# A vision block on eight cores: the FFN bias preset in PSUM by VectorE, the output product in three fp16 products, and a new start

## The chip, the cores and the metric

One Trainium2 chip; the program runs on its 8 NeuronCores, each on half of one of four images, without any exchange between them. The time is that of the slowest core, in device microseconds. Each core has TensorE (matmuls into PSUM), VectorE, ScalarE, GpSimd and SyncE, which here only issues loads and stores.

## The reference

x has shape (4, 64, 64, 64): four images of 64x64 positions with 64 channels. With 256 features, 16 heads of 16, and 1024 hidden features:

```python
y = depthwise_conv3x3(x) + conv_b            # 64 channels
y = gelu(y @ proj_w.T + proj_b)              # 256 features
h = y * rsqrt(mean(y*y) + 1e-4) * norm_w     # the tower's token
q, k, v = heads(ln(h) @ Wq + bq), ...        # q and k: softmax over the 16 features of a head
att = (q @ (k.T @ v)) / (q . sum(k)) + q
h = h + att @ Wo + bo
f = layer_norm(ln(h), ln1_g, ln1_b) @ ternary(w1).T + b1
f = layer_norm(gelu(f), ln2_g, ln2_b) @ ternary(w2).T + b2
return h + f
```

The sums over k and v run over all 4096 tokens of an image, so each core computes keys and values for the whole image and queries, attention and FFN for its own half, 2048 tokens.

## The kernel before, in words

Tokens lie on partitions in tiles of 128. A group is four tiles: a = 0 to 7 for the keys (two tiles of the core's own half, two of the other), m = 0 to 3 for the core's own blocks of 512 tokens. Units i = 0 to 7 are softmaxes of keys, 8 to 11 those of the queries.

Convolution (lines 272 and 1347): block 0 has all nine taps on VectorE, block 1 all nine on TensorE as products with diagonal matrices (built by ScalarE from `ident`, line 719), blocks 2 to 4 have six taps on VectorE and three on TensorE; `PE_TAPS` says so. Line 288 projects to 256 features and adds a bias row that comes from the convolution's bias (lines 264 and 1565). ScalarE takes the Gelu and its squares (732, 737), GpSimd multiplies by norm_w into z (1061), VectorE takes statistics, epsilons and variance of z (1368 to 1393), GpSimd the power -0.5 (1069), ScalarE writes the normed tile (746). Then come transposes (307), the split of the transposed tile in a high and a low fp16 part (755 on ScalarE, 1395 on VectorE), logits in three fp16 products (314), the softmax (top and shift on VectorE, exponential on ScalarE, sums on VectorE, product with the reciprocal on GpSimd, 1402 to 1425 and 1090), and the fp32 product of keys and tokens (332), which fills one bank over all eight groups.

For a block m of 512 tokens: `attend` (399) and `divide` (1501), `add_q` on GpSimd (1110), `transpose_y` (411), ScalarE copies the transposed tile as fp32 (781), `output_product` (419), `add_h` on VectorE (1509), whose other input is z times its rms, made by `weigh_h` on GpSimd (1082). After a norm on GpSimd (1130) the tile is split in high and low fp16 parts; `up` (440) makes eight tiles of 128x512 in two PSUM banks in turn, ScalarE takes Gelu and squares (799, 811), TensorE transposes (453), ScalarE and VectorE split again (818, 1542), and `down` (460) sums two fp16 products per tile into the other two banks. `center_out` and `scale_out` (1552, 1558) end a block, and SyncE stores it.

Biases are added by TensorE: a product of `unit_rows` with a matrix whose few filled rows hold the bias as high and low parts. In `up` and `output_product`:

```python
mm(ps[:], unit_rows[:], b1_rows[:, n], start=False, stop=True).then_inc(S["f1_done"], 1)
ins = mm(psK[j][:, u * D:(u + 1) * D], unit_rows[:], out_bias[:], start=False, stop=True, skip_group_check=True)
```

The b1 row is made by lines 347, 1459, 793 and 1547, the bo row by 1574. Since `up` ends a tile by itself, it waits only for the Gelu of the tile two before it (`need(pe, S[free], count)`).

The order of the work is written out by hand, per engine, as a list of calls (TensorE from 483, ScalarE 827, GpSimd 1202, VectorE 1590). Each engine runs its list in order, and waits on semaphores inside the calls. SyncE's list (lines 231 to 250) loads the columns (taps and scales) first, then x in four pieces with proj, the bias row and norm_w between them, then the weights, and w1 and w2 last. GpSimd first makes all constants (1166), and `ident`'s users wait for the last of them (`consts`).

Of the kernel before, what the change touches and what calls it, by code (L numbers as in the profile page):

```python
# [16 lines left out]
F16 = mybir.dt.float16  # L17
ALU = mybir.AluOpType
# [18 lines left out]
B1ROWS = (64, 96)  # L37
# [6 lines left out]
def vit_block(nc, x, cols_in, proj_in, rows_in_, bc_in, wqk_in, last_in, wv_in, wo_in, b1_in, w1_in, w2_in, out):  # L44
# [18 lines left out]
    with ctx:  # L63
# [15 lines left out]
        wo = sb("wo", [P, KH, D])  # L79
        w1T = sb("w1T", [P, KH, HID], F16)  # L80
# [3 lines left out]
        out_bias = sb("out_bias", [P, D], F16)  # L84
# [11 lines left out]
        b1f = sb("b1f", [P, HID])  # L96
        b1_rows = sb("b1_rows", [P, HID], F16)
# [4 lines left out]
        lnb16 = sb("lnb16", [P, KH, 2, P], F16)  # L102
# [55 lines left out]
        qT, yT = (sb(n, [P, KH, TOK]) for n in ("qT", "yT"))  # L158
# [4 lines left out]
        def bank(name):  # L163
# [7 lines left out]
        names = """x_in0 x_in1 x_in2 x_in3 cols_in proj_in rows_in norm_in bo_in b2_in b1_in wqk_in wvo_in w12_in columns_ready consts const_step prep_step biases weights_ready wqk_centred wv_centred wqk_high  # L171
            bias_cols_done conv_bias_done diag_done taps_done conv_copied conv_step proj_done gelu_done ssq_done z_done normA_step epsA_done varA_done rstdA_done rms_done shiftA_done tot_out xn_done
            xT_done xThi_done xTlo_done logit_done max_done shift_done exp_done hsum_done rs_done k_done q_done m_done
            abs_done tot_done compared w16_done vec_ready rows_done rows_out b1sum_done b1_added b1_split b1_folded spread_done folded
            m_out mT_done mT_out ctx_done ksums_ready kv_ready
            hw_done out_bias_ready qT_done qT_out qc_done rden_done num_done y_done yT_done yT_out wo_done h2_done normB_step
# [28 lines left out]

        def last_load(pair):
            return next(i for i, r in enumerate(XCH) if r >= 2 * GR * (pair + 1) + 2)
# [9 lines left out]
        with nc.Block() as block:  # L217

            @block.sync
            def _(sp):  # L220
# [40 lines left out]
            def _(pe):  # L261
                mm, tr = nc.tensor.matmul, nc.tensor.transpose

# [43 lines left out]
                def transpose_x(a, h, free, count):  # L307
                    pe.wait_ge(S["xn_done"], a + 1)
# [33 lines left out]

# [4 lines left out]
                def fold_b1(j, free, count):  # L347
# [4 lines left out]
                    for i, (h, k) in enumerate(parts):  # L352
                        ins = mm(psP[j][:], lnb16[:, h, k, :], w1T[:, h, j * HALF:(j + 1) * HALF], start=(i == 0), stop=(i == len(parts) - 1))
# [1599 lines left out]
```

## Time and profile before

| | us |
|---|---|
| median of 3 runs (lowest, highest) | 252.45 (251.85, 252.75) |
| the profiled execution's own time | 252.29 |
| its span, on its slowest core (core 4) | 250.6 |
| spans of the eight cores | 248.0 to 250.6 |
| busy TensorE, VectorE, ScalarE, GpSimd | 220.9, 184.6, 153.2, 126.3 |
| granted TensorE clock, mean over the span by core | 0.959 to 0.986 |

All rows are of core 4; the other cores' stages agree with its within about 2 us. A busy time counts matmuls up to their modelled end, so that the difference of two start times in the chain says better than a mean duration what a matmul costs. In a row of a group, "idle before" is how long the engine had nothing to do just ahead of such instructions, and behind the arrow stands what ended it. A line of a table or chain with "x4" is four records; an fp32 matmul has two.

### The profile page before, as it was taken

The page shows a single profiled execution, that of the slowest core. Times are in us where ns is not written, and L with a number is a line of the kernel's source. Part 1 is how long each engine was busy: PE and PEld are TensorE (multiplying, and loading weights), DVE is VectorE, ACT ScalarE, POOL GpSimd, SP SyncE. Part 2 cuts the span into 40 slices and gives each one's busy share as a digit, 9 for nine tenths or more (in the row PEclk, how much of TensorE's full clock was granted, in tenths as well). Part 3 has the DMA queues.
Part 4 walks back from the last instruction along what each step waited for, and adds up shares of the span by engine and source line. Part 5 has one row for each costly group of instructions (what it writes and reads, how often), then busy time and mean ns, then how long its engine had stood idle before and what let it go on. Part 6 is the DMA issues. An engine that isn't in the chain of part 4 may idle for free. (4 is left out here: it accounts for less than half of the span.)

```text
span 250.6 us, 4229 instructions; the slowest of 8 cores (248.0 to 250.6 us)
## 1 busy us (share of the span) xinstructions
PE 220.9 (88%) x1434; PEld 165.7 (66%) x1434; DVE 184.6 (74%) x405; ACT 153.2 (61%) x350; POOL 126.3 (50%) x160
## 2 busy tenths in 40 slices
PE   0798388586989999999989989999999999999990
PEld 0653246355867887887778866679677767768780
DVE  0718999979999999998989987274447733744485
ACT  2446389959989561200433156697589497887850
POOL 6029385625686596946651889704620570034040
PEclk9999889779999999999999999999999999999998
DMA  5990000000000000000000000000002000101013
GB/s 105 322 374 14 0 5 0 1 0 0 3 0 4 1 0 3 0 0 0 3 0 3 1 0 0 3 0 0 3 1 84 3 0 0 46 0 46 1 67 101
DMA packets 4255, 7.47 MB, mean 30 GB/s; under 512 B 517, under 2 KB 2952, under 8 KB 3978
## 3 DMA queue, kind: packets, MB, share of 16 engines
q1 hardware_dynamic: 4234, 7.21, 8.8%
q8 instruction: 11, 0.18, 0.3%
q14 instruction: 10, 0.08, 0.1%
HBM read 5.11 MB, written 2.10 MB: 29 GB/s over the span
## 5 line engine op out<-in xcount | busy, mean ns | idle before, releaser
L1544 DVE SCALAR_TENSOR_TENSOR e_keys<-psX,g2c,xs 128x512 f16<-128x512 f32 x32 | 23.8, 748 | 23.9 <-ACT xs L821 23.7
L450 PE MATMUL psP<-w1T,xs 128*128 128x512 f16 x128 | 32.9, 379 | 0.0
L337 PE MATMUL psM<-xs,e_keys 128*128 128x256 f32 x128 | 30.4, 384 | 1.7 <-POOL e_keys L1098 1.7
L467 PE MATMUL psM<-w2T,xs 128*128 128x256 f16 x128 | 29.5, 273 | 0.0
L328 PE MATMUL psK<-wqk_hi,xT_hi 128*128 128x256 f16 x96 | 26.7, 278 | 3.2 <-DVE xT_lo L1397 2.9
L467 PE MATMUL psM<-w2T,e_keys 128*128 128x256 f16 x128 | 29.5, 272 | 0.0
L337 PEld LDWEIGHTS psM<-xs,e_keys 128*128 128x128 f32 x128 | 23.3, 190 | 6.4 <-POOL e_keys L1098 3.7
L328 PE MATMUL psK<-wqk_hi,xT_lo 128*128 128x256 f16 x96 | 26.8, 279 | 0.0
L328 PE MATMUL psK<-wqk_lo,xT_hi 128*128 128x256 f16 x96 | 26.7, 279 | 0.0
L821 ACT ACTIVATE xs<-psX,g2c 128x512 f16<-128x512 f32 x32 | 21.7, 683 | 7.0 <-PE psX L457 7.0
L808 ACT ACTIVATE late<-psP,gelu_scale 128x512 f32<-128x512 f32 x32 | 21.8, 683 | 6.4 <-PE psP L451 6.2
L1098 POOL TENSOR_TENSOR e_keys<-e_keys,rs 128x512 f32<-128x512 f32 x16 | 19.6, 1240 | 10.0 <-DVE rs L1425 10.0
L283 PE MATMUL psM<-xpad,q_all 128*128 128x256 f32 (+1 forms) x36 | 16.4, 603 | 7.5 <-DMA xpad<-in_x 7.5
L815 ACT ACTIVATE gjunk<-late 128x512 f16<-128x512 f32 x32 | 20.0, 626 | 0.2
L457 PE MATMUL psX<-ident,late 128*128 128x128 f32 x128 | 19.1, 273 | 0.0
L450 PEld LDWEIGHTS psP<-w1T,xs 128*128 128x128 f16 x128 | 12.4, 98 | 10.0 <-DVE xs L1539 0.2
L1128 POOL TENSOR_TENSOR y<-xs,bc 128x1024 f32<-128x1024 f32 x4 | 9.4, 2358 | 18.4 <-DMA out<-y 18.3
L1067 POOL TENSOR_TENSOR z_own<-y,bc 128x512 f32<-128x512 f32 x8 | 10.6, 1327 | 16.0 <-ACT y L735 16.0
L1405 DVE TENSOR_REDUCE mx<-psK 128x32 f32<-128x512 f32 x24 | 16.0, 671 | 2.2 <-PE psK L328 2.2
L457 PEld LDWEIGHTS psX<-ident,late 128*128 128x128 f32 x128 | 15.3, 141 | 3.1 <-issue 0.5
L1366 DVE SCALAR_TENSOR_TENSOR conv<-xpad,cols,conv 128x512 f32<-128x512 f32 (+1 forms) x23 | 16.6, 722 | 0.2
L427 PE MATMUL psK<-wo,yT 128*128 128x256 f32 x64 | 16.0, 381 | 0.0
(166 smaller groups left out, 539.2 us busy)
## 6 DMA issues: line engine op xcount, KB each, us to landing
late<-in_w SPq DMA_DIRECT2D x2, 1024.0 KB, 9.4
out<-y SPq DMA_DIRECT2D x6, 256.0 KB, 2.1
xpad<-in_x SPq DMA_DIRECT2D x3, 264.0 KB, 6.5
late<-in_wqk SPq DMA_DIRECT2D x1, 512.0 KB, 6.9
out<-y SPq DMA_DIRECT2D x4, 128.0 KB, 1.8
late<-in_last SPq DMA_DIRECT2D x1, 384.0 KB, 7.9
xpad<-in_x SPq DMA_DIRECT2D x1, 330.0 KB, 6.3
bc<-in_bc SPq DMA_DIRECT2D x2, 128.0 KB, 6.4
```

What stands on the lines that cost most here:

```text
L283: ins = mm(psM[1][:, 0:rows * W].rearrange("p (r w) -> p r w", w=W), diag[:, k, :], xpad[:, first + dy:first + dy + rows, dx:dx + W], star ...
L328: ins = mm(dst, xa[:, a, h, tok], wa[:, h, w], start=(u == 0 and k == 0), stop=(k == len(parts) - 1), skip_group_check=True)
L337: ins = mm(psM[0][:, h * D:(h + 1) * D], e_keys[:, a % ER, t, h * P:(h + 1) * P], xs[:, a % XR, t, :], start=(a == 0 and t == 0 and h == 0 ...
L450: mm(ps[:], xa[:, h, t * P:(t + 1) * P], w1T[:, h, n], start=(k == 0 and xa is x2T_hi[m % 2]), stop=False)
L457: ins = tr(psX[c % 2][:, t * P:(t + 1) * P], g[m % 2][:, t, c * P:(c + 1) * P], ident[:])
L467: ins = mm(psM[t // 2][:, (t % 2) * D:(t % 2 + 1) * D], ga[:, c % HB, t * P:(t + 1) * P], w2T[:, c, :], start=(c == 0 and t % 2 == 0 and g ...
L808: fn(g[m % 2][:, t, half * HALF:(half + 1) * HALF], psP[s % 2][:], ACT.Gelu, scale=gelu_scale[:], accum_out=gsum[:, half, t:t + 1]).then_i ...
L815: fn(gjunk[:, s % 2, :], g[m % 2][:, t, half * HALF:(half + 1) * HALF], ACT.Square, accum_out=gsum[:, 2 + half, t:t + 1]).then_inc(S["sq_d ...
L821: fn(g_hi[:, c % HB, :], psX[c % 2][:], ACT.Copy, scale=g2c[:, c:c + 1]).then_inc(S["ghi_done"], 1)
L1098: tt(e, e, r, ALU.mult).then_inc(done, 1)
L1366: stt(acc, win, cols[:, TAPS + k:TAPS + k + 1], acc, ALU.mult, ALU.add).then_inc(S["conv_step"], 1)
L1544: stt(g_lo[:, c % HB, :], psX[c % 2][:], g2c[:, c:c + 1], g_hi[:, c % HB, :], ALU.mult, ALU.subtract).then_inc(S["glo_done"], 1)
```

## The change

It rewrites these parts, and the four lists of calls:

- `up` writes onto a bank that VectorE has filled with the bias (`preset`); the bias product of TensorE is gone, and with it the b1 row in fp16. b1 is loaded as a broadcast over all partitions.
- `output_product` is six fp16 products per 128 tokens: high y by high wo, high y by low wo, low y by high wo. ScalarE and VectorE make the parts (`take_yT`, `low_y`, `high_wo`, `split_wo`); `add_h` scales back. bo is loaded as a broadcast and added by GpSimd (`add_bo`).
- The epsilons, the negated mean and the split of the scale vectors go from VectorE to GpSimd.
- The folds of the FFN's rows go through another bank (psK1 for psP).
- The loads: x's first piece is SyncE's first load; columns and the bias row are issued by ScalarE.
- The start: `ident` has its own semaphore and is made first; constants that are needed late are made late; 20 products of zeros run on TensorE ahead of the first tap; ScalarE takes a Gelu of a zero at once; `conv_bias` stands behind the second tap, and `project(0)` ahead of the last three taps of block 1.
- z's norm signals each tile by itself; its helpers for GpSimd and VectorE exist, but `NORM_Z = "AAAA"` and the lists call only ScalarE's, as before. `PE_TAPS` is unchanged.

```diff
+WARM = 20
+YS = 16.0
+NORM_Z = "AAAA"
...
-                load(cols[:], cols_in, "cols_in")
                 load_x(0)
                 load(proj[:], proj_in, "proj_in")
-                load(brow[0:1, :], rows_in_, "rows_in")
...
-                for part in (0, 32):
-                    load(bo_bc[part:part + 1, :], bc_in[:, D:2 * D], "bo_in")
+                load(bo_bc, broadcast(1), "bo_in")
...
-                for part in B1ROWS:
-                    load(b1f[part:part + 1, :], b1_in, "b1_in")
+                load(b1_bc[:], b1_in.to_broadcast([P, HID]), "b1_in")
...
+                def warm_up():
+                    pe.wait_ge(S["zeros_done"], 1)
+                    for _ in range(WARM):
+                        mm(psX[1][:, 0:D], zeros[:, 0:P], zeros[:], start=True, stop=True)
...
                 def output_product(m, j, free, count):
                     if j == 0:
                         pe.wait_ge(S["yT_out"], 2 * m + 2)
+                        pe.wait_ge(S["wolo_done"], 1)
                     need(pe, S[free], count)
-                    need(pe, S["out_bias_ready"], 1 - m)
...
-                        for h in range(KH):
-                            mm(psK[j][:, u * D:(u + 1) * D], yT[:, h, t * P:(t + 1) * P], wo[:, h, :],
-                               start=(u == 0 and h == 0), stop=False, skip_group_check=True)
-                        ins = mm(psK[j][:, u * D:(u + 1) * D], unit_rows[:], out_bias[:], start=False, stop=True, skip_group_check=True)
+                        parts = [(h, ya, wa) for h in range(KH) for ya, wa in ((yT_hi, wo_hi), (yT_hi, wo_lo), (yT_lo, wo_hi))]
+                        for k, (h, ya, wa) in enumerate(parts):
+                            ins = mm(psK[j][:, u * D:(u + 1) * D], ya[:, h, t * P:(t + 1) * P], wa[:, h, :],
+                                     start=(u == 0 and k == 0), stop=(k == len(parts) - 1), skip_group_check=True)
...
-                def up(m, s, free, count):
+                def up(m, s):
...
-                        pe.wait_ge(S["b1_folded"], 1)
-                    need(pe, S[free], count)
+                    pe.wait_ge(S["preset_done"], 2 * T * m + s + 1)
...
-                    mm(ps[:], unit_rows[:], b1_rows[:, n], start=False, stop=True).then_inc(S["f1_done"], 1)
+                    ins.then_inc(S["f1_done"], 1)
...
+                def load_columns():
+                    act.dma_start(cols[:], cols_in).then_inc(S["cols_in"], 16)
+                    act.dma_start(brow[0:1, :], rows_in_).then_inc(S["rows_in"], 16)
+
+                def early_gelu():
+                    act.wait_ge(S["zeros_done"], 1)
+                    fn(early[:], zeros[:, 0:1], ACT.Gelu)
...
                     act.wait_ge(S["cols_in"], 16)
-                    act.wait_ge(S["consts"], 1)
+                    act.wait_ge(S["ident_done"], 1)
...
-                    fn(yT[:, h, :], psX[h][:], ACT.Copy).then_inc(S["yT_out"], 1)
+                    fn(yT_hi[:, h, :], psX[h][:], ACT.Copy, scale=YS).then_inc(S["yThi_done"], 1)
...
+                def add_bo(a):
+                    if a == 0:
+                        pool.wait_ge(S["bo_in"], 16)
+                    pool.wait_ge(S["hw_done"], a + 1)
+                    part = z_own[:, 2 * a:2 * a + 2, :]
+                    tt(part, part, bo_bc.unsqueeze(1).to_broadcast([P, 2, D]), ALU.add).then_inc(S["hb_done"], 1)
...
+                def preset(m, s, free, count):
+                    if m == 0:
+                        dve.wait_ge(S["b1_added"], 2)
+                    need(dve, S[free], count)
+                    half = s // T
+                    copy(psP[s % 2][:], b1_bc[:, half * HALF:(half + 1) * HALF]).then_inc(S["preset_done"], 1)
...
+                def low_y(m, h):
+                    if h == 0:
+                        need(dve, S["wo_done"], 2 * m)
+                    dve.wait_ge(S["yThi_done"], 2 * m + h + 1)
+                    stt(yT_lo[:, h, :], psX[h][:], YS, yT_hi[:, h, :], ALU.mult, ALU.subtract).then_inc(S["yT_out"], 1)
```

In the lists, each `preset` waits for `g_done` of the tile two before (`preset(1, 0, "g_done", 7)`). Much else is in another place: ScalarE reads w1 and w2 for their mean magnitudes behind group 2 and in group 3 (before: behind group 4), VectorE's comparisons with them come earlier too, and unit 11 of the queries comes behind the output product of block 0: its exponential now stands directly ahead of the first Gelu of the FFN.

## Rows read from the trace of the kernel before

**Rows 1.** Stretches of the span: busy us of each engine, granted clock, DMA share, GB/s.

```profile
0.00:20.03 20.03, 12.36 (x40) 7.72 (x40) 5.82 (x17) 8.47 (x24) 6.98 (x28) 1.00 0.79 255
20.03:60.00 39.97, 28.12 (x158) 17.09 (x159) 38.08 (x97) 30.15 (x75) 23.88 (x24) 0.87 0.00 1
60.00:162.07 102.07, 97.54 (x641) 78.53 (x640) 91.53 (x191) 50.77 (x97) 71.86 (x66) 1.00 0.00 1
162.07:244.95 82.88, 82.85 (x597) 62.41 (x597) 45.91 (x94) 63.85 (x156) 23.58 (x44) 1.00 0.06 20
244.95:250.60 5.65, 0.00 (x0) 0.00 (x0) 3.24 (x8) 0.00 (x0) 0.00 (x0) 0.80 0.28 93
```

**Rows 2.** Chain that ended last, 162 to 245 us: start, us, what.

```profile
165.55 0.86 PE psP L450 x4
166.41 0.22 PE psP L451
...
194.66 0.86 PE psK L427 x4
195.53 0.11 PE psK L429
```

**Rows 3.** Timeline of 0 to 20 us: start, us, engine, line, what.

```profile
1.23 0.42 SPq L222 DMA_DIRECT2D xpad<-in_x  x1
...
5.00 1.28 ACT L722 ACT_TABLE_LOAD   x1 [5.00 <-POOL sel L1196]
...
7.52 5.86 PE L283 MATMUL psM<-xpad,q_all 128*128 128x256 f32 x14 [7.52 <-DMA xpad<-in_x]
...
12.09 0.39 DVE L1568 MEMSET unit_rows<- 1x128 f16 x2
...
14.67 0.41 DVE L1570 TENSOR_SCALAR proj_bias<-psK 1x256 f16<-1x256 f32 x1 [2.19 <-PE psK L270]
...
16.13 1.28 ACT L735 ACT_TABLE_LOAD   x1
...
17.43 1.08 ACT L735 ACTIVATE y<-psP 128x512 f32<-128x512 f32 x2
...
20.03 0.75 DVE L1361 SCALAR_TENSOR_TENSOR conv<-xpad,cols,psM 128x512 f32<-128x512 f32 x1 [4.06 <-PE psM L283]
```

**Rows 4.** Groups of VectorE, by form: busy us, mean ns, idle before; then line 1439 alone.

```profile
L1544 DVE SCALAR_TENSOR_TENSOR e_keys<-psX,g2c,xs 128x512 f16<-128x512 f32 x32 | 23.8, 748 | 23.9 <-ACT xs L821 23.7
...
L1555 DVE SCALAR_TENSOR_TENSOR late<-g2w_bc,smF,psM 128x256 f32<-128x256 f32 x16 | 6.9, 475 | 4.7 <-PE psM L467 4.7
...
L1374 DVE BATCH_NORM_STATS2 stA<-z_own 128x6 f32<-128x256 f32 x16 | 5.9, 409 | 0.0
...
L1380 DVE TENSOR_SCALAR smA<-ssq 128x4 f32<-128x4 f32 x8 | 5.6, 696 | 0.0
...
L1579 DVE SCALAR_TENSOR_TENSOR out_bias<-bc,out_bias 1x256 f16<-1x256 f32 x1 | 1.4, 1370 | 0.0
...
L1550 DVE TENSOR_TENSOR b_rows<-b1f,b_rows 1x1024 f16<-1x1024 f32 x1 | 1.3, 1261 | 0.1
L1381 DVE TENSOR_SCALAR smA<-ssq 128x4 f32<-128x4 f32 x8 | 1.3, 157 | 0.0
...
L1363 DVE TENSOR_SCALAR conv<-xpad,cols 128x256 f32<-128x256 f32 x1 | 0.4, 352 | 7.6 <-DMA xpad<-in_x 7.6
...
L1439 DVE TENSOR_SCALAR late<-late,tern x2: 1180/1666/2153, 69.3 to 99.9; 128x2048 f16<-128x2048 f32 x2
```

**Rows 5.** Groups of GpSimd; then line 1088 alone: ns min/median/max.

```profile
L1067 POOL TENSOR_TENSOR z_own<-y,bc 128x512 f32<-128x512 f32 x8 | 10.6, 1327 | 16.0 <-ACT y L735 16.0
...
L1088 POOL TENSOR_TENSOR z_own<-z_own,rms x8: 1034/1038/3087, 91.6 to 160.4; 128x512 f32<-128x512 f32 x8
```

**Rows 6.** Timeline near 112 us: VectorE's ternary operation and a product of GpSimd.

```profile
112.17 2.82 DVE L1443 SCALAR_TENSOR_TENSOR w2T<-late,tern 128x2048 f16<-128x2048 f32 x1
...
112.80 3.09 POOL L1088 TENSOR_TENSOR z_own<-z_own,rms 128x512 f32<-128x512 f32 x1
```

More of the change, by code:

```diff
@@ L101, in vit_block @@
         vec16 = sb("vec16", [P, NC, 4], F16)
-        lnb16 = sb("lnb16", [P, KH, 2, P], F16)
+        lnb16 = sb("lnb16", [P, KH, 2], F16)
+        zeros = sb("zeros", [P, D], F16)
+        early = sb("early", [P, 1])
+        vecs = sb("vecs", [P, 2 * NC + KH])
         fold_rows = sb("fold_rows", [4, D])
@@ L1167, in constants @@
                     step = S["const_step"]
+                    nc.gpsimd.memset(zeros[:], 0.0).then_inc(S["zeros_done"], 1)
                     nc.gpsimd.memset(ident[:], 0.0).then_inc(step, 1)
-                    nc.gpsimd.memset(mask[:], 1.0).then_inc(step, 1)
+                    pool.wait_ge(step, 1)
+                    nc.gpsimd.affine_select(out=ident[:], in_=ident[:], compare_op=ALU.not_equal, fill=1.0, base=0,
+                                            pattern=[[-1, P]], channel_multiplier=1).then_inc(S["ident_done"], 1)
@@ L1175, in constants, with late_constants @@
-                    nc.gpsimd.memset(ones[:], 1.0).then_inc(step, 1)
+                    pool.wait_ge(step, 5)
+                    for at in (0, 32):
+                        nc.gpsimd.memset(two_rows[:, at:at + 1], 1.0).then_inc(step, 1)
+                    nc.gpsimd.memset(mask[:], 1.0).then_inc(step, 1)
                     nc.gpsimd.memset(xs[:, :, :, D - 1:D], XS).then_inc(step, 1)
+                    nc.gpsimd.memset(mhalf[:], -0.5).then_inc(S["consts"], 1)
+                def late_constants():
+                    step = S["const_step"]
+                    m = mask[:].rearrange("p (b i) -> p b i", i=HD)
@@ L1251, in _ @@
                 normalise(4, 1)
+                add_bo(0)
                 weigh_h(1)
@@ L1643, in _ @@
-                gather_z(3)
-                convolve(4, 3)
-                shift(0, 1)
-                top(1, 0)
-                epsilons(4)
-                variance_z(3)
+                convolve(4, 4)
+                under(0)
+                top(1, 0)
+                convolve(4, 5)
+                shift(1, 0)
+                top(1, 1)
+                low_xT(2, 0)
+                shift(1, 1)
+                low_xT(2, 1)
+                ternary(0)
+                head_sums(0)
+                invert_sums(0)
@@ L1702, in _ @@
                 invert_sums(3)
+                stats_z(7, 0)
+                stats_z(7, 1)
+                gather_z(7)
                 low_xT(6, 0)
+                variance_z(7)
                 top(5, 0)
+                low_xT(6, 1)
+                shift(5, 0)
+                top(5, 1)
                 head_sums(4)
-                top(5, 1)
-                low_xT(6, 1)
+                shift(5, 1)
                 invert_sums(4)
-                shift(5, 0)
-                shift(5, 1)
-                ternary(0)
+                top(6, 0)
+                norm_columns()
                 low_xT(7, 0)
-                top(6, 0)
-                head_sums(5)
+                low_xT(7, 1)
                 shift(6, 0)
                 top(6, 1)
-                low_xT(7, 1)
+                head_sums(5)
                 shift(6, 1)
                 invert_sums(5)
-                under(1)
                 top(7, 0)
@@ L1757, in _ @@
                 divide(0, 3)
+                head_sums(10)
+                fold_rows_out()
+                invert_den(1, 0)
                 add_b1(0)
+                divide(1, 0)
+                low_y(0, 0)
+                invert_den(1, 1)
+                invert_den(1, 2)
+                divide(1, 1)
+                low_y(0, 1)
+                divide(1, 2)
+                invert_den(1, 3)
+                invert_sums(10)
+                divide(1, 3)
+                add_b1(1)
+                add_h(0, 0)
@@ L1799, in _ @@
+                divide(2, 2)
+                divide(2, 3)
                 gather_h2(1)
+                low_g(0, 1)
                 variance_h2(1)
+                preset(0, 6, "g_done", 5)
+                low_g(0, 2)
+                head_sums(11)
+                preset(0, 7, "g_done", 6)
+                low_y(2, 0)
+                low_y(2, 1)
+                preset(1, 0, "g_done", 7)
+                invert_sums(11)
+                low_x2(1, 0)
+                low_x2(1, 1)
+                preset(1, 1, "g_done", 8)
```

974 lines of the change are left out of this document (488 added, 486 removed).

## Prediction

> **What bounds the kernel now.** First the five stretches of the span [rows 1]. Up to 20 us the DMA engines are the busiest part. From 20 to 60 us VectorE is busy 38.1 of 40.0 us, ScalarE 30.2 and TensorE 28.1 at a mean granted clock of 0.87. From 60 to 162 us TensorE (97.5) and VectorE (91.5 of 102.1) are both nearly full. From 162.07 to 244.95 TensorE is busy for 82.85 of 82.88 us, VectorE for 45.9 and ScalarE for 63.9. The last 5.65 us are VectorE and stores. Second, the chain that ended last [rows 2]: it runs through TensorE alone from 162 to 245 us, so in that stage a matmul taken away is time, as long as nothing else is late. The rows of the chain give true issue times: four fp16 products of 512 columns 0.86 us, the bias product behind them 0.22, two fp32 products of 256 columns (four records) 0.86, the fp16 bias product of 256 columns 0.11.
>
> Third, the start [rows 3]. x is the second load on SyncE's queue and is issued at 1.23 us; TensorE and VectorE begin at 7.5. Then VectorE waits 2.19 us for the bias product of TensorE, ScalarE waits and loads its Gelu table at 16.13, the first Gelu begins at 17.43, and VectorE waits another 4.06 us, until 20.03, for the taps of pair 0.
>
> **Part by part.** Two phrases of the title move nothing: the three taps per block on TensorE and z's norm on ScalarE are in the kernel before already (its norm's only caller is ScalarE). What is left:
>
> *FFN bias.* 32 bias products go: 32 x 0.216 = 6.9 us of TensorE. 32 copies of 128x512 from SBUF into PSUM come on VectorE. The trace has no such copy. Lower end: a one-source operation on 2048 columns in SBUF took 1180 ns at its fastest, 0.58 ns a column, so 0.30 us for 512. Upper end: the two-source operation on 512 columns with one in PSUM, 0.748 us [rows 4]. I take 0.62: the one-source tap of 256 columns took 0.352, and 256 more columns cost 0.27 (748 less 475 ns). So 19.8 us of VectorE (9.6 to 23.9). The Trainium skill, "VectorE: DVE Perf Modes", section "Why PSUM operands drop a tier", says that with an operand in PSUM and fp32 data the doubled rate is not to be had; by that rule the lower end falls away and the copy costs 512 columns at one a cycle. No row here has a copy into PSUM.
>
> *Output product.* Per 128 tokens: from 0.86 + 0.11 to six fp16 products of 0.109, 0.65 [rows 2]. Saved: 0.32 x 16 = 5.1 us of TensorE. Added: eight low halves of y on VectorE at 0.748 = 6.0 us, one split of wo, an operation of 512 columns on each of ScalarE and VectorE (0.75 or less, in the third stretch, where ScalarE is half idle [rows 1]), and bo added by GpSimd, 8 operations of 128x512 with one broadcast input. For these the nearest row is 1.33 us [rows 5], so 10.6 us; between the 1.04 of an undisturbed product and the 3.09 of a blocked one the whole is 8 to 25 us. GpSimd is busy 71.9 of 102 us in the third stretch [rows 1]; a block's addition of the output product waits for its two, but all but the last stand in GpSimd's queue well ahead of that product. I cost it at nothing; if that cover is gone, each late group delays its norm by about 1.3 us, 5 us in all.
>
> *Epsilons, negated means and vector splits to GpSimd.* The first of the two epsilon operations has only four columns, but took 696 ns on average, and its twin behind it 157 [rows 4]. Eight pairs leave VectorE: 6.8 us, of which 4.3 is waiting. In [rows 6] the same is seen the other way: a GpSimd product that began 0.63 us into VectorE's ternary operation took 3.09 us, where the median of its eight is 1.04 [rows 5]. On GpSimd each pair costs about 0.4 us and stands before the power, which waits for it through VectorE: the chain of a group gets two hops longer, beside work that has slack. The Trainium skill, "SBUF — State Buffer", section "Who interferes with whom", has the rule: an exclusive lock on a port pair shared by the two, held for the whole instruction. The trace agrees: 3.09 against 1.04 us. The rule also speaks against this change, since bo's eight operations are new holders of that lock; it would raise them toward the upper end above. The bias chain for wo's product goes too: 1.37 us for its last step and some 0.55 for the two before. So do the splits of the b1 row (1.26 us for the low half, and two row additions).
>
> *Start.* x goes first on SyncE's queue (1.23 to 0.79 us: -0.44), the columns come by ScalarE's queue. The identity is ready some 3 us before all other constants, so ScalarE, which waited for GpSimd until 5.00, has its diagonals done before x lands. Its queue gets two loads ahead of them, about 0.4 us each as on SyncE's, while it would sit idle. Twenty products of zeros run on TensorE before x is there. The first seven taps (14 records) took 5.86 us, 0.84 each, where the same 256 fp32 columns take 0.43 in [rows 2]: half rate, 1.2 GHz. With the products of zeros ahead of them they may run at 2.4. The bias product goes before tap 2 and is long done when VectorE's nine taps end at 12.09 - 0.5 = 11.6. The bias work behind them is the memsets (0.39) and three operations like that of 0.41 at 14.67, without the wait 1.7 us: 13.3. The bias products of the projection take 4 x 0.11 and a hop or two, so the first Gelu begins at about 14.0 instead of 17.43: its table is there. The last three taps of block 1 (3 x 0.43), their copy (0.4) and three taps of twice the columns for pair 0 (3 x 0.86) end near 18.5: VectorE's second wait ends 1.5 us earlier, and it has done group 0's four statistics (0.41 each in [rows 4], 1.5 by their starts) inside it. So VectorE is 3.0 us ahead at 20 us.
>
> *Loads.* bo and b1 become broadcasts (128 and 512 KB). They stand before w1 and w2, which land some 2.5 us later at the 255 GB/s of the first stretch. They were in before 20 us (the share of the DMA engines is 0.00 behind it [rows 1]), and ScalarE reads w1 only behind the squares of groups 0 to 2. SyncE issues one load fewer ahead of x and four fewer in all. Nothing.
>
> **Sum.** 20 to 60 us: VectorE loses five epsilon pairs (5 x 0.85 = 4.3) and 1.9 of bo. If it alone bounds the stage, it ends 3.0 + 6.2 = 9.2 us earlier; if ScalarE, TensorE's half-clock stretches or GpSimd's answers bound it, only the 3.0 stay. I take 5.5. From 60 to 162 us: 10 of the 16 output products and 5 of the 32 bias products of up have their starts there, 3.2 + 1.1 = 4.3; VectorE loses three epsilon pairs (2.6), the b1 rows and the vector splits (1.26 for the dearest of some ten, by estimate 5 in all) and gets 5 copies (3.1), 6 low halves (4.5) and a split (0.7): even. I take 3.5. From 162 on: 6 x 0.32 + 27 x 0.216 = 7.8 us of TensorE, 82.9 to 75. VectorE then has 45.9 + 27 x 0.62 + 1.5 = 64.1 us of work in it, ScalarE 63.9: both at 85% behind a TensorE that should not wait. In-order queues that full lose some: I take 5.0 instead of 7.8. What is late next is the copy into the bank, and before it the exponential of unit 11, which now stands directly ahead of the first Gelu of the FFN with a table load between them. The end, 5.65 us, stays. Sum: 5.5 + 3.5 + 5.0 = 14.0 us. The profiled execution took 252.29 us for a span of 250.6, 0.16 under the median of 252.45 of the three runs; 252.4 - 14.0 = **238.4 us**.
>
> **Rivals.**
> *All of it comes through.* 9.2 + 4.3 + 7.8 = 21.3: 231 us. For it: VectorE's 95% in the second stretch and every step of the order written anew. Against: TensorE stood idle for 4.5 us in the third stretch, full as it was [rows 1].
> *VectorE becomes the bound of the FFN.* At 0.748 a copy, and with two blocks sharing its queue, it has 67.6 us of work plus head-of-line waits (it waited 23.7 us for ScalarE's high halves [rows 4]; those waits are harmless only while it has time to spare). Then the last stage keeps its 82.9 us and the gain is 3.0 to 9.0: 243 to 249, worked as 246.
> *Slower: the product waits for its copy.* Each up product now waits for the copy, and the copy for the Gelu two tiles before; behind a waiting copy stand the low halves that TensorE needs as well. If each of 32 waits costs 0.44 us, 14 us are gone; at 0.7 (a copy queued behind one 0.748 us low half) it is 252.4 - 14.0 + 22 = 260. Against: round the loop it is Gelu 0.54 (two of 512 columns took 1.08 [rows 3]), copy 0.62, product 0.86, some 2.2 us with the hops for each of two banks, 1.1 per tile, where TensorE's own work gives 75/32 = 2.3.
> *The words hold, the time stays.* Only where the losses happen to equal the gains.
>
> **Numbers.** Forecast 0.56; all of it 0.10; VectorE as the bound 0.21; slower 0.10; no change 0.03. The measurement tells about 0.3% from no change. Faster 0.87, within 0.3% 0.03, slower 0.10. The range takes in the first three cases: 231 to 250 us, leaving out what is beyond 250 and the lowest tail, under 2 in 10.
>
> **What the profile after would show.** Right: the first Gelu near 14 us and no table load in front of it; copies at 0.6 to 0.65 us; VectorE 80 to 90% busy from the first up product on, TensorE with 2 to 4 us of waits there, on those copies; stage lengths near 54, 98.5 and 78. Wrong: copies of 0.3 us (then the VectorE case falls), waits of TensorE on VectorE over 8 us in the last stage, GpSimd's bo as releaser of the addition, or a first Gelu at 14 us with the stage still ending at 60, which would mean that ScalarE or the clock bounds it: ScalarE would then show no idle time there.

## The result, and the profile after

The kernel after takes **237.38 us** (median of 4 runs, 236.90 to 238.14), the kernel before in the same sitting 252.30 (251.85 to 252.75): a ratio of 0.941, with a 95% interval of 0.938 to 0.944. The forecast was 238.4, in a range of 231 to 250. The sum was 1 us off, but two of its terms missed by 3 to 4 us each, on opposite sides: that the total came so close is luck.

The profiled execution took 237.49 us for a span of 235.8 on its slowest core, core 6; all rows of after are of that core. First the page: busy times, and the 40 slices.

```profile
PE 210.7 (89%) x1438; PEld 162.0 (69%) x1438; DVE 200.1 (85%) x408; ACT 150.5 (64%) x349; POOL 142.4 (60%) x197
...
PE   7994598696799999999999999999998999999990
```

TensorE lost 10.2 us of work, VectorE and GpSimd gained 15.5 and 16.1. The next windows are cut at two landmarks that every kernel of this study has: VectorE's first operation that takes up TensorE's three taps from PSUM ("pair 1" below and in the expectations, "pair 0" in the prediction; 20.03 us in before, 20.32 here) and `take_m`, VectorE's copy of the product of keys and tokens (118.99 in before). The third row runs from there to TensorE's last product; columns as in [rows 1]. The stretch of before is the first row, those of after follow.

```profile
118.99:244.92 125.93, 123.47 (x864) 93.23 (x862) 80.33 (x173) 83.80 (x191) 53.87 (x74) 1.00 0.04 14
```

```profile
20.32:60.00 39.68, 30.52 (x166) 19.77 (x166) 36.38 (x69) 31.54 (x80) 28.21 (x39) 0.83 0.13 48
60.00:116.35 56.35, 54.62 (x358) 46.30 (x359) 53.98 (x104) 30.90 (x58) 45.40 (x51) 1.00 0.00 1
116.35:230.00 113.65, 110.23 (x844) 86.63 (x842) 97.54 (x207) 80.61 (x188) 58.11 (x78) 1.00 0.04 13
```

Up to `take_m` the kernel gained 2.6 us (118.99 to 116.35; 3.0 on the mean of the eight cores, 117.6 to 114.6), behind it 12.3 (125.9 to 113.7); the end, 5.65 us, became 5.77. Behind `take_m` TensorE's busy time fell by 13.2 us, and its idle time rose from 2.5 to 3.4.

VectorE's and GpSimd's groups that answer to [rows 4, 5], by form:

```profile
L1523 DVE COPY psP<-b_bc 128x512 f32<-128x512 f32 x32 | 21.6, 686 | 1.8 <-ACT late L819 1.7
L1608 DVE SCALAR_TENSOR_TENSOR e_keys<-psX,g2c,xs 128x512 f16<-128x512 f32 x32 | 23.5, 742 | 8.6 <-ACT xs L832 8.6
L1571 DVE SCALAR_TENSOR_TENSOR yT_lo<-psX,yT_hi 128x512 f16<-128x512 f32 x8 | 5.4, 682 | 0.1
L1432 DVE SCALAR_TENSOR_TENSOR conv<-xpad,cols,conv 128x512 f32<-128x512 f32 x15 | 14.8, 986 | 0.1
L1453 DVE SCALAR_TENSOR_TENSOR smA<-mvA,smA 128x4 f32<-128x4 f32 x8 | 3.4, 426 | 3.5 <-POOL smA L1089 3.5
...
L1118 POOL TENSOR_TENSOR z_own<-z_own,bc 128x512 f32<-128x512 f32 x8 | 10.1, 1267 | 0.0
```

The copy into PSUM takes 686 ns. VectorE's wait for ScalarE's high halves fell from 23.7 to 8.6 us: presets fill what was idle time. A part of the chain that ended last shows the one detour that it still makes away from TensorE after 158 us (start, us, what):

```profile
172.17 0.88 PE psP L460 x4
173.07 0.45 ACT late L819
...
174.46 0.75 DVE e_keys L1608
...
175.50 0.59 DVE psP L1523
176.30 1.03 POOL smB L1153
...
179.89 1.42 DVE y L1621
181.31 0.68 DVE yT_lo L1571
182.12 0.63 PE psX L468 x4
182.75 1.31 PE psK L440 x12
```

From 182 to 230 us it is TensorE alone, 0.86 per `up` tile without a bias product, and 1.31 for twelve products of 0.109. The detour passes VectorE's queue, with a preset and a low half of y in it. TensorE waits for that low half, by the same 0.8 us on each of the eight cores:

```profile
PE psX L468 <- DVE yT_lo L1571: 0.8, 1, 0.8
```

The start: VectorE's, GpSimd's and ScalarE's timelines. Each answers to a line of [rows 3].

```profile
4.52 0.35 DVE L1429 TENSOR_SCALAR conv<-xpad,cols 128x256 f32<-128x256 f32 x1 [4.52 <-DMA cols<-in_cols]
...
19.03 1.25 DVE L1453 SCALAR_TENSOR_TENSOR smA<-mvA,smA 128x4 f32<-128x4 f32 x1 [3.47 <-POOL smA L1089]
20.32 0.75 DVE L1427 SCALAR_TENSOR_TENSOR conv<-xpad,cols,psM 128x512 f32<-128x512 f32 x1
```

```profile
17.13 1.26 POOL L1139 TENSOR_TENSOR late<-late 128x512 f32<-128x512 f32 x1 [2.77 <-DMA late<-in_last]
18.48 0.19 POOL L1088 TENSOR_SCALAR smA<-ssq 128x4 f32<-128x4 f32 x1
18.73 0.19 POOL L1089 TENSOR_SCALAR smA<-ssq 128x4 f32<-128x4 f32 x1
```

```profile
11.20 1.09 ACT L755 ACTIVATE y<-psP 128x512 f32<-128x512 f32 x2 [3.76 <-PE psP L316]
...
20.30 1.06 ACT L840 ACTIVATE wqk_hi<-late 128x1024 f16<-128x1024 f32 x1 [5.61 <-POOL late L1139]
```

The first Gelu is 6.2 us earlier than before, and VectorE at pair 1 is 0.3 us *later*. In between stands a short line on GpSimd: the epsilons of group 0 (0.19 us each) came behind `centre_weights(0)`, which waited for a load (`in_last`) until 17.13, and VectorE waited 3.47 us for them.

These are the slowest core of either kernel, and that load lands at very different times on different cores. Core by core (us from the issue of `in_last` to its landing; start of pair 1; "freed" is the kernel of the second trial below, in its longer sitting):

| core | 0 | 1 | 2 | 3 | 4 | 5 | 6 | 7 |
|---|---|---|---|---|---|---|---|---|
| in_last, before | 7.6 | 13.1 | 9.0 | 10.2 | 7.9 | 12.0 | 12.2 | 12.4 |
| in_last, after | 12.6 | 12.6 | 11.4 | 11.2 | 8.2 | 11.8 | 13.5 | 10.7 |
| in_last, freed | 13.0 | 12.0 | 8.2 | 12.1 | 11.0 | 11.1 | 8.2 | 11.7 |
| pair 1, before | 18.30 | 19.60 | 19.31 | 18.36 | 20.03 | 19.39 | 18.96 | 18.68 |
| pair 1, after | 19.39 | 19.45 | 18.29 | 18.00 | 17.80 | 18.64 | 20.32 | 17.51 |
| pair 1, freed | 16.60 | 15.83 | 16.27 | 16.58 | 16.45 | 16.25 | 16.53 | 16.05 |

In after, pair 1 starts 3.2 us behind the start of `centre_weights(0)` on every core, and the core on which the load lands last is the slowest. On the mean of the cores pair 1 is 0.4 us ahead of before (18.7 for 19.1), not behind; either way nearly all of the lead of the first Gelu (11.3 for 16.5 on the mean) is gone.

### The profile page after: what moved, and what is told of

It is laid out like the page before. It is cut to its first block and busy times, and to the rows that moved or that the text cites. A ratio compares the mean times of both kernels' runs of the same rounds, so it can differ in the third digit from the quotient of the medians.

```text
span 235.8 us, 4292 instructions; the slowest of 8 cores (233.0 to 235.8 us)
## 1 busy us (share of the span) xinstructions
PE 210.7 (89%) x1438; PEld 162.0 (69%) x1438; DVE 200.1 (85%) x408; ACT 150.5 (64%) x349; POOL 142.4 (60%) x197
## 3 DMA queue, kind: packets, MB, share of 16 engines
q1 hardware_dynamic: 4368, 7.84, 11.7%
## 5 line engine op out<-in xcount | busy, mean ns | idle before, releaser
L460 PE MATMUL psP<-w1T,xs 128*128 128x512 f16 x128 | 32.3, 379 | 0.5 <-DVE xs L1603 0.5
L349 PE MATMUL psM<-xs,e_keys 128*128 128x256 f32 x128 | 29.8, 382 | 1.2 <-POOL e_keys L1134 1.2
L340 PE MATMUL psK<-wqk_hi,xT_lo 128*128 128x256 f16 x96 | 26.2, 273 | 0.0
L1523 DVE COPY psP<-b_bc 128x512 f32<-128x512 f32 x32 | 21.6, 686 | 1.8 <-ACT late L819 1.7
L1149 POOL TENSOR_TENSOR xs<-xs,q_all 128x512 f32<-128x512 f32 x8 | 10.2, 1271 | 17.7 <-DVE xs L1564 17.7
L1134 POOL TENSOR_TENSOR e_keys<-e_keys,rs 128x512 f32<-128x512 f32 x16 | 16.6, 1056 | 5.1 <-DVE rs L1491 5.0
L295 PE MATMUL psM<-xpad,q_all 128*128 128x256 f32 (+1 forms) x36 | 15.5, 566 | 4.4 <-issue 4.1
L468 PE MATMUL psX<-ident,late 128*128 128x128 f32 x128 | 18.5, 273 | 0.8 <-DVE yT_lo L1571 0.8
L460 PEld LDWEIGHTS psP<-w1T,xs 128*128 128x128 f16 x128 | 12.2, 98 | 10.0 <-DVE xs L1603 0.8
L1432 DVE SCALAR_TENSOR_TENSOR conv<-xpad,cols,conv 128x512 f32<-128x512 f32 (+1 forms) x23 | 18.7, 812 | 0.4
L1084 POOL TENSOR_TENSOR z_own<-y,bc 128x512 f32<-128x512 f32 x8 | 11.2, 1396 | 7.6 <-ACT y L755 7.6
## 6 DMA issues: line engine op xcount, KB each, us to landing
late<-in_w SPq DMA_DIRECT2D x2, 1024.0 KB, 11.8
bc<-in_bc SPq DMA_DIRECT2D x3, 128.0 KB, 11.7
late<-in_last SPq DMA_DIRECT2D x1, 384.0 KB, 13.5
```

The source lines that it names most:

```text
L340: ins = mm(dst, xa[:, a, h, tok], wa[:, h, w], start=(u == 0 and k == 0), stop=(k == len(parts) - 1), skip_group_check=True)
L349: ins = mm(psM[0][:, h * D:(h + 1) * D], e_keys[:, a % ER, t, h * P:(h + 1) * P], xs[:, a % XR, t, :], start=(a == 0 and t == 0 and h == 0 ...
L460: ins = mm(psP[s % 2][:], xa[:, h, t * P:(t + 1) * P], w1T[:, h, n], start=False, stop=(k == len(parts) - 1), skip_group_check=True)
L468: ins = tr(psX[c % 2][:, t * P:(t + 1) * P], g[m % 2][:, t, c * P:(c + 1) * P], ident[:])
L1134: tt(e, e, r, ALU.mult).then_inc(done, 1)
L1432: stt(acc, win, cols[:, TAPS + k:TAPS + k + 1], acc, ALU.mult, ALU.add).then_inc(S["conv_step"], 1)
```

## The experiments

Theory 1: from `take_m` on TensorE's own work sets the time and what was saved there came through; the lead of the start was lost behind that load. Rivals: the new order of the lists did it, not the arithmetic (2); VectorE is a bound beside TensorE (3); the stage from 20 to 80 us gives any lead back (4). For each experiment I give the median, its difference to the 237.38 of after, and, because `take_m` comes up to 3 us apart from core to core, the length from `take_m` to TensorE's last product on the slowest core of its profile. Over the eight cores this length varies by 0.04 us in before (125.94 to 125.98), and in after from 113.65, on the slowest core, to 114.5. Five other profiles of kernels that leave that part alone give 113.65 three times, 113.98 and 114.11 (the last and one of the first are the same kernel). So a length of 113.1 or less differs from after, although the medians hardly tell.

**FFN bias back on TensorE, first form.**

```diff
-                    pe.wait_ge(S["preset_done"], 2 * T * m + s + 1)
+                    need(pe, S["g_done"], 2 * T * m + s - 1)
...
+                    mm(psP[s % 2][:], unit_rows[:], b1_16[:, n], start=False, stop=True).then_inc(S["f1_done"], 1)
...
-                preset(0, 0, "b1_added", 1)
+                split_b1()
```

> The kernel after, with the FFN's bias added by TensorE again: 32 products of 512 columns with the bias in fp16 (high and low row), no preset by VectorE. Theory 1 (from the middle of the kernel on, TensorE's own work sets the time, so what is saved there comes through): TensorE has 32 x 0.216 = 6.9 us more to do, VectorE 32 x 0.686 = 22 us less; time 243 to 245, with TensorE at over 99% from 156 us on. Theory 2 (the gain came from the new order of the lists and the start, not from the arithmetic): 237 to 239. Theory 3 (VectorE, 85% busy, is a bound of the FFN beside TensorE, so the presets cost something of their own, as the low halves of y did): 240 to 242.5.

247.22 us (246.84 to 247.52), 9.8 over after: above every theory's range. It adds something of its own, `split_b1`, two operations of VectorE that write the fp16 rows in the place of `wo` (an earlier form, with a tile of their own, did not fit into SBUF and gave no time). VectorE's timeline, and GpSimd's beside it:

```profile
138.85 2.80 DVE L1521 TENSOR_SCALAR wo<-b_bc 128x1024 f16<-128x1024 f32 x1
141.69 1.21 DVE L1522 SCALAR_TENSOR_TENSOR wo<-b_bc,wo 1x1024 f16<-1x1024 f32 x1
...
143.54 1.40 DVE L1602 SCALAR_TENSOR_TENSOR xs<-psX,g1c,xs 128x512 f16<-128x512 f32 x2
```

```profile
138.75 2.36 POOL L1165 TENSOR_TENSOR y<-xs,bc 128x1024 f32<-128x1024 f32 x1
```

TensorE's waits name who is late behind it (total, times, longest):

```profile
PE psP L462 <- DVE xs L1602: 3.7, 1, 3.7
```

So this run doesn't price the bias: 3.7 of its 9.8 us are that wait. The second form makes the rows on ScalarE, which is mostly idle at that point:

```diff
+                def half_b1():
+                    act.wait_ge(S["b1_added"], 2)
+                    act.wait_ge(S["wolo_done"], 1)
+                    fn(b1_16[:], b1_bc[:], ACT.Copy, scale=BROW / 2).then_inc(S["b1_split"], 1)
```

> As the trial with the FFN's bias on TensorE, whose 247.2 us held a wait of 3.7 us of up's first product behind VectorE's split of the bias row; here ScalarE makes the bias rows in one operation (this leaves out the low part of the fp16 bias), and VectorE has neither the split nor the presets. Theory 1 (what TensorE's own work saves comes through): 237.4 + 6.9 = 244.3 (243.3 to 245.2), the wait gone. Theory 3 (VectorE beside it): 240 to 242.5. If it stays at 246 to 247.5, the extra 2.9 us were not that wait, but a cost of the bias products beyond 0.216 each.

241.85 us (241.10 to 242.16), +4.5; length 118.72, +5.1. TensorE's busy time is up by 6.2, its idle time down from 3.4 to 2.3:

```profile
115.01:233.73 118.72, 116.47 (x876) 90.16 (x874) 79.18 (x175) 81.81 (x189) 58.13 (x78) 1.00 0.04 12
```

Inside theory 3's range, under theory 1's: of 6.9 us of TensorE by the sum, 6.2 show in its busy time and 5.1 in the length. The 1.2 us between are waits of after that are gone: the 0.8 for the low half of y, and 0.4 of a wait for GpSimd.

**The output product in fp32 again.**

```diff
-                        parts = [(h, ya, wa) for h in range(KH) for ya, wa in ((yT_hi, wo_hi), (yT_hi, wo_lo), (yT_lo, wo_hi))]
+                        for h in range(KH):
+                            ins = mm(psK[j][:, u * D:(u + 1) * D], yT[:, h, t * P:(t + 1) * P], wo[:, h, :],
...
-                low_y(0, 0)
```

> The kernel after, with the output product as two fp32 products per 128 tokens again (bo stays with GpSimd; the eight low halves of y, and the split of wo, go). Theory 1: 16 x (0.86 - 0.65) = 3.4 us more of TensorE, 6 us less of VectorE: 240.8 us (240 to 241.5). Theory 2 (order, not arithmetic): 237 to 238. Theory 3 (VectorE co-bound): 238 to 239.5, as VectorE's low halves are gone.

238.54 us (238.27 to 239.06): +1.1; length 114.93, +1.3, at 3.0 more of busy time:

```profile
115.96:230.89 114.93, 113.18 (x812) 89.15 (x810) 93.76 (x199) 80.82 (x188) 57.71 (x78) 1.00 0.04 13
```

Theory 3's range again. Without the low half of y the path from y to its output product is one step of VectorE shorter, and waits of TensorE go with it: the 0.8 us for that half, 0.5 at the first `up` product and 0.3 at an output product. That pays back 1.7 of the 3.0 us that the slower product costs.

**Both undone.**

> The kernel after with both pieces of TensorE's arithmetic undone: bias products in up (rows made by ScalarE; this leaves out the low part of the fp16 bias) and the fp32 output product. Alone they cost 4.5 and 1.1 us, where TensorE's own work grew by 6.9 and 3.4. In after, TensorE stands idle for 3.4 us between take_m and its last product. Theory A (the two add up as they did alone, each hidden in part behind VectorE's work): 237.4 + 5.6 = 243.0 (242.3 to 243.7), TensorE's idle time there falls below 1 us. Theory B (some 1 to 2 us of waits belong to neither part, so the idle time can be filled only once and together they cost more than alone): TensorE's busy time 110.2 + 9.2 to 10.3, idle 1.5 to 2.5, time 244.3 to 246. If it is below 242, the new order of the lists is worth more than the arithmetic.

244.47 us (244.18 to 245.44), where before took 252.63 in that sitting. The ratio, 0.968 (0.965 to 0.971), against the 0.941 of after makes it +6.8; length 121.06, +7.4, where the two alone give 5.1 and 1.3:

```profile
116.05:237.11 121.06, 119.66 (x844) 92.71 (x842) 75.64 (x167) 81.95 (x189) 57.66 (x78) 1.00 0.04 12
```

Theory B in the time and in the busy time added, 9.4 us; idle are 1.4. The waits of after are shared: alone the two undoings remove 1.2 and 1.7 us of idle time, together 2.0, and the 0.8 us for the low half of y is gone in either. Theory 2, that the order of the lists made the gain and not the arithmetic, falls as it stands: with the new order, but the arithmetic of before in these two places, nearly half of the 14.9 us is gone. But the other 8 us stay: some 3 up to `take_m`, and 4.9 behind it, which are taken apart below. What the order alone is worth there no run shows.

**Half of each preset.**

```diff
-                    copy(psP[s % 2][:], b1_bc[:, half * HALF:(half + 1) * HALF]).then_inc(S["preset_done"], 1)
+                    copy(psP[s % 2][:, 0:D], b1_bc[:, half * HALF:half * HALF + D]).then_inc(S["preset_done"], 1)
```

> The kernel after, with each preset copy over 256 of its 512 columns; this leaves out the FFN's bias (b1) of half the hidden features. VectorE has about 32 x 0.33 = 10 us less. Theory 1 (TensorE's work bounds; the presets are hidden at their full width): 237.4 within 0.5. Theory 3 (VectorE is a bound beside TensorE): 1.5 to 5 us less, 232.5 to 236.

236.49 us (236.24 to 236.88), -0.9; length 113.10 (113.10 to 113.13 over the eight cores), -0.55:

```profile
115.97:229.07 113.10, 109.93 (x844) 86.91 (x842) 90.82 (x207) 80.48 (x188) 58.09 (x78) 1.00 0.04 13
```

The time lies between the two ranges: theory 1 allowed 0.5 us less, theory 3 wanted 1.5 or more. A copy takes 421 ns instead of 686, so VectorE has 8.3 us of copies less (not 10) and is busy for 6.7 less in this stretch. The width of the copies is nearly hidden; VectorE's load as such is no bound, though theory 3's numbers came true twice above.

**No addition of bo by GpSimd.**

> The kernel after without GpSimd's eight additions of bo; this leaves out bo. The recorded prediction costs them at nothing, at 5 us if their cover is gone, and by the contention rival at some more through VectorE. Theory 1 (TensorE's work bounds that stretch): 236.9 to 237.6. Rival (GpSimd, 88% busy from 80 to 116 us, delays the chain of the queries by them, or its work slows VectorE's): 235 to 236.5, with take_m's or the first attend's start 1 us or more earlier.

236.94 us (236.23 to 237.06), -0.4, and the interval of its ratio (0.936 to 0.942) overlaps that of after; length 112.45, -1.2 (112.1 to 112.6 over the eight cores). The median lies in theory 1's range, the length says that there is a price of 1.2 us. The timelines show where it comes from. In after, in the detour:

```profile
179.82 1.27 POOL L1118 TENSOR_TENSOR z_own<-z_own,bc 128x512 f32<-128x512 f32 x1
179.89 1.48 DVE L1621 SCALAR_TENSOR_TENSOR y<-late,smF,y 128x256 f32<-128x256 f32 x1
```

The same operation of VectorE, without the addition of bo:

```profile
178.87 0.77 DVE L1613 SCALAR_TENSOR_TENSOR y<-late,smF,y 128x256 f32<-128x256 f32 x1
```

On all eight cores of after it begins 0.1 us behind the last addition of bo and takes 1.47 to 1.48 us; without the addition it takes 0.48 to 0.77. The low half of y stands behind it in VectorE's queue, and TensorE's wait of 0.8 us for that half is gone in this run. The rival's reason, that GpSimd's work slows VectorE's, is true at this place; its time is not.

**x first, on the kernel before.**

```diff
-                load(cols[:], cols_in, "cols_in")
                 load_x(0)
...
+                act.dma_start(cols[:], cols_in).then_inc(S["cols_in"], 16)
+                act.dma_start(brow[0:1, :], rows_in_).then_inc(S["rows_in"], 16)
```

> The kernel before, with one edit: x's first piece is SyncE's first load, the columns and the bias row are issued by ScalarE. The recorded prediction has 0.44 us for it. If the 3 us by which x landed earlier in the kernel after (4.5 for 7.5 us) come from this edit, x lands near 4.5 here and VectorE's and TensorE's taps begin 2 to 3 us sooner (ScalarE's diagonals, ready after 5.0, then hold TensorE). Theory 1 (start counts through VectorE's second stage): first two-source tap of pair 1 at 17.5 to 19 for 20.03, time 250 to 251.5. Rival (x lands early there only since fewer packets stand before it, or the start is swallowed later): x lands after 6.5 us, or the time is 252.3 within 0.4.

252.12 us, ratio 1.000 (0.998 to 1.001): the rival's time, but not for its first reason, as x did land early. Lines of the timeline of its slowest core:

```profile
4.58 0.35 DVE L1363 TENSOR_SCALAR conv<-xpad,cols 128x256 f32<-128x256 f32 x1 [4.58 <-DMA cols<-in_cols]
...
7.00 2.47 PE L281 MATMUL psM<-xpad,q_all 128*128 128x256 f32 x5 [7.00 <-ACT q_all L722]
...
14.29 0.41 DVE L1570 TENSOR_SCALAR proj_bias<-psK 1x256 f16<-1x256 f32 x1 [4.82 <-PE psK L268]
...
17.05 1.08 ACT L735 ACTIVATE y<-psP 128x512 f32<-128x512 f32 x2
```

VectorE's first tap comes 3 us sooner than on the slowest core of before (4.58 for 7.59), and 1.5 on the mean of the eight cores (4.6 for 6.1). Nothing uses it: TensorE waits for ScalarE's diagonals, as it did until 6.85 on seven cores of before, and VectorE for the bias product behind the taps. The first Gelu moves by 0.38 us here, by 0.1 on the mean.

**Group 0 ahead of the weights, first trial** (on after).

```diff
                 weigh(0, 1)
-                centre_weights(0)
                 epsilons(0)
-                centre_weights(1)
                 power_z(0)
                 mean_z(0)
+                centre_weights(0)
                 weigh(1, 0)
...
                 gelu_y(1, 1)
+                high_weights()
                 square_y(1, 0)
```

> The kernel after, with GpSimd's list changed: the epsilons, power and negated mean of group 0 stand ahead of the centring of the weights, which waits for a load until 17.1 us, and ScalarE's high part of the weights stands behind the Gelu of group 1. Theory 1 (the front's gain was given back behind that load: VectorE waited 3.47 us for the epsilons): VectorE's first tap of pair 1 starts at 16.5 to 17.5 for 20.3, take_m 2 to 3.5 us earlier, time 234 to 235.5. Theory 4 (the stage from 20 to 116 us is bound by something that the start doesn't move, and gives it back): the tap starts at 17, but time 237.0 to 237.8.

VectorE was at pair 1 at 16.89 (3.4 us sooner), and the time is 237.66 us (237.43 to 237.83): theory 4, it seemed. But TensorE's and ScalarE's waits between 20 and 80 us name a new stop:

```profile
PE psP L311 <- ACT psP L763: 6.3, 4, 4.9
```

```profile
ACT wqk_hi L840 <- POOL late L1139: 3.3, 1, 3.3
```

`high_weights` waits on ScalarE for the same load's work, and behind it now stood the squares of group 1, which free the bank that the projection of group 2 needs. At VectorE's comparison with the mean magnitudes (48.92 us in after) the lead was down to 0.7 us.

**Second trial.** ScalarE's `high_weights` goes behind the norms of group 0, and GpSimd's late constants behind group 2's product.

> The kernel after, with epsilons, power and mean of group 0 ahead of GpSimd's centring as in the first trial of this, but now ScalarE's high part of the weights also stands behind the norms of group 0 (in the first trial the squares of group 1 stood behind it, 3.34 us, and the projection of group 2 waited 4.95 us for them), and GpSimd's late constants behind group 2's product. Theory 1 (a lead at the start counts, once nothing gives it back): VectorE is 2 to 3 us ahead at its first tap of pair 1 and still at the magnitudes' comparison (44.1 us in after), time 234.5 to 235.7. Theory 4 (the stage from 20 to 80 us gives back any lead, being bound by ScalarE and TensorE's clock): ahead at 17 us, but 1 us or less ahead at the comparison, time 236.8 to 237.7.

235.31 us (234.70 to 235.49); 3.0 us ahead at the comparison, 3.3 at `take_m` (113.08), 2.8 at TensorE's last product. Theory 4 falls. This version beats both kernels; a second, longer sitting follows.

> The freed start again, with more rounds, as the base of its neighbour in this call and for an interval beside the kernel after: 235.5 (235.0 to 236.0).

235.56 us (235.01 to 235.81), ratio 0.934 (0.931 to 0.936): 1.8 us under after. The 3.1 us at `take_m` (116.35 to 113.24) are between the slowest cores of two profiles; on the mean of the eight cores it is 1.7 (114.6 to 112.9). With the queue freed, a late `in_last` no longer makes a core late (table above).

**The same without the products of zeros.** (`WARM = 0`)

> The second trial of the freed start (235.5 us), without the twenty products of zeros. If TensorE's granted clock at the first taps hangs on them, the first seven taps' records go from some 0.43 to 0.84 us each, block 1's last taps and so the first tap of pair 1 on VectorE come 1 to 3 us later than 16.6 us, time 236 to 238. If not, or if VectorE's own nine taps and the bias chain set the first projection, 235.5 within 0.5.

238.36 us (238.22 to 238.46), +2.8 over the freed start. TensorE's first rows without, and with them:

```profile
5.42 2.05 PE L295 MATMUL psM<-xpad,q_all 128*128 128x256 f32 x4 [5.42 <-ACT q_all L742]
...
9.69 3.78 PE L295 MATMUL psM<-xpad,q_all 128*128 128x256 f32 x8
```

```profile
5.45 1.10 PE L295 MATMUL psM<-xpad,q_all 128*128 128x256 f32 x4
...
8.02 2.00 PE L295 MATMUL psM<-xpad,q_all 128*128 128x256 f32 x8
```

Twelve records take 5.83 us without the products of zeros and 3.10 with them, nearly half: that is the step from 1.2 to 2.4 GHz by the durations. Pair 1 starts at 20.74 instead of 16.53, and TensorE's last product ends 4.0 us later in the profile; the medians show 2.8 of it. The granted clock of this stretch reads 1.00 in both profiles, so here the durations tell the level, not that row.

**Epsilons back on VectorE.** On after, each pair directly ahead of `variance_z`, and `power_rms` behind `mean_z(7)`.

> The kernel after, with the two epsilon operations of each group back on VectorE, directly ahead of the variance of z (the reciprocal root of GpSimd for z's rms comes one place later for it). If VectorE's load matters up to 80 us, 8 x 0.5 to 0.85 us come back, 2 to 4 us of them in the time: 239 to 241. If the wait on GpSimd for group 0's epsilons was worth more than their load (3.47 us once), 236 to 237. If neither matters, 237.4 within 0.5.

239.06 us (238.73 to 239.67): +1.7, in the range given for a VectorE load that matters. Pair 1 started at 16.42, but the lead, 3.1 us at some 25 us, was down to 0.3 by 49, and `take_m` came at 117.31. The operations themselves are cheap in this place:

```profile
L1440 DVE TENSOR_SCALAR smA<-ssq 128x4 f32<-128x4 f32 x8 | 1.3, 159 | 0.0
L1439 DVE TENSOR_SCALAR smA<-ssq 128x4 f32<-128x4 f32 x8 | 1.2, 152 | 0.0
```

So 2.5 us of work, hardly any of it the waiting of [rows 4] (the first of the two takes 152 to 299 ns over the cores, 387 to 700 in before). Yet 4.1 us lie between its `take_m` and that of the freed start (3.4 on the mean of the cores), which begins pair 1 at the same time on the slowest core. Its list of GpSimd still has the power of group 0 behind the centring (ScalarE waited 5.1 us for powers), so I can't say how the 4.1 split between that and VectorE's work.

## Why the prediction was right, and where it was not

- *TensorE bounds from `take_m` on, and a matmul taken away is time*: right, and the taken share was too small. Of 12.0 us counted, 8.5 were taken (3.5 and 5.0), for losses in full queues. The stage got 12.3 shorter. Its busy time fell by 13.2: the 12.0, and 0.9 for the first fold of b1 (4 fp16 products of 512 columns at 0.216), which after does at 74 us, ahead of `take_m`. So the 12.0 came whole, but for 0.9 us of more idle time. The queues' losses exist, as the undoings show (5.1 of 6.9, 1.3 of 3.4, together 7.4 of 10.3 come through), but before had 2.5 us of idle time too, and that the sum left out: what counts is the difference of the two idle times. The 1.7 us of bo's bias products were not undone by themselves; the 4.9 us between "both undone" and before hold them, the 0.9 of the fold and 1.1 of idle time, and 1.2 stays without a name.
- *The start, 3.0 us ahead at pair 1*: this step failed. It was 0.3 behind between the slowest cores, 0.4 ahead on the mean. The sentence that was wrong is "beside work that has slack", said of the epsilons' chain on GpSimd: ahead of it in that queue stood `centre_weights(0)`, which waits for in_last. The load itself is not slower than it was: it took 13.5 us to land on the slowest core of after and 7.9 on that of before, but 7.6 to 13.1 over the cores of before and 8.2 to 13.5 over those of after. In before pair 1 doesn't follow it (core 1, where it takes longest, is ahead of core 4, where it takes 7.9); in after it does, and that load makes the slowest core. Costing the loads at nothing overlooked what waits for them. (That they were all in before 20 us holds on two cores of before; on five others the DMA engines are still busy for 32 to 60% of the stretch from 20 to 30 us.) The freed start gives the step's own number back: 3.5 us ahead of before at pair 1, 2.8 on the mean.
- Within the start, x was taken 0.44 us sooner and came 3.0 sooner on the slowest cores, 1.6 on the mean; the first Gelu was forecast for 14.0 and began at 11.20 (no table load ahead of it, as forecast); the clock of the first taps, a "may", is worth 2.8 us once the queue is freed.
- *20 to 60 us, 5.5 taken in all*: 2.6 came by `take_m` (3.0 on the mean of the cores). With the queue freed it is 5.8 (118.99 less 113.24), 4.7 on the mean, so the 5.5 was about the worth of a start without the stop.
- *The prices*: the copy 0.62 taken, 0.686 measured (bounds 0.30 and 0.748); low half of y 0.748 and 0.682; bo 1.33 and 1.267. On the copy, the rule of the Trainium skill cited in the prediction ("VectorE: DVE Perf Modes", "Why PSUM operands drop a tier") gave the better end: the trace agrees, with 686 ns. VectorE's load from 156 us on is 61.6 of 74.0 us, 83%, as said; TensorE waits 1.2 us there, where 2 to 4 were forecast.
- *VectorE as the bound* (0.21): no. Its copies can fall by 8.3 us for a gain of 0.55 to 0.9. It costs by its place in the path (the low half of y, for which TensorE waits 0.8 us), not by its sum. *Slower, the product waits for its copy* (0.10): the copies waited 1.7 us in all for Gelus, and their products next to nothing.
- *bo at nothing*: 0.4 us by the median, 1.2 by the length, and through VectorE, not through a late addition. *Epsilons*: of their 4.3 us of waiting 1.1 to 2.2 stand now at the next small operation, `variance_z` (422 to 426 ns over the cores, for 150 to 290), and the taps got dearer (957 to 1030 ns for 848 to 931).

## What to carry to other kernels

When an operation moves to another engine's list, go through everything ahead of it there, and ask what each waits for, loads too: an operation of 0.19 us behind a load made VectorE wait 3.5 us, and the first attempt to clear the way only moved the stop to ScalarE's list. Look at every core before you call a load slow: the slowest core of one kernel had an early load, that of the other a late one. Price a saving on the bounding engine in full, and its losses as the idle time after less the idle time before. Parts undone one at a time need not add up: undo them together once.

## What was not expected of the hardware

- The first load: x issued at 1.23 us behind the columns took 4.1 to 6.3 us to land over the cores of before; issued at 0.79 with the columns on ScalarE's queue, 3.0 to 3.8 over those of after. The same load of 384 KB, issued by the same list, takes from 7.6 to 13.1 us on different cores of one execution. Why, no run shows.
- Small additions on GpSimd cost VectorE time. The operation of VectorE shown above took 1.48 us beside an addition of bo and 0.48 to 0.77 without it, and a 128x1024 operation took 2.80 us where GpSimd's 128x1024 product began 0.1 us ahead of it and took 2.36. The port lock that the prediction cited from the Trainium skill ("SBUF — State Buffer", "Who interferes with whom") acts in this direction as well: the trace agrees, with 1.48 for 0.77 us. The taps of 128x512 had means of 848 to 931 ns over the cores of before, 957 to 1030 in after and 990 to 1063 in the freed start; but 1032 to 1076 with the epsilons back on VectorE, where GpSimd has less to do, so what made the taps dearer is not shown.
- TensorE's first products take 0.49 us a record of 256 fp32 columns, and 0.26 with the products of zeros ahead, under a granted clock of 1.00 in both profiles.
